# Cross-attention scores in float32r, with keys and queries split into high and low parts

**Trace summary.** One profiled execution on the slowest core, in us unless ns is written; L12 is line 12 of the kernel. 1 busy time (PEld: TensorE's weight loads), 2 busy tenths in 40 slices (PEclk: granted clock), 3 DMA queues, 4 the chain that ended last, 5 costly groups with the idle time before them and its releaser, 6 DMA issues.

```text
span 2308.4 us, 27121 instructions
## 1 busy us (share of the span) xinstructions
PE 2060.7 (89%) x9777; PEld 1351.1 (59%) x9777; DVE 1493.0 (65%) x2013; ACT 864.5 (37%) x1362; POOL 105.1 (5%) x166
## 2 busy tenths in 40 slices
PE   5999999999998798999999988987888888969997
PEld 3555555556565697777777745845555555534443
DVE  2899998776767448999997335534555551056664
ACT  2533333211120237888886213313444442021221
POOL 0000000110101030000001100001000000000000
PEclk9999999999999799999999997589999999979998
DMA  5556653623223138999996200040211200300000
GB/s 188 190 169 174 189 171 102 241 89 122 85 93 128 40 108 313 362 360 361 361 360 255 91 0 1 0 175 1 103 52 51 96 7 1 150 0 5 10 5 11
DMA packets 89051, 301.39 MB, mean 131 GB/s; under 512 B 11352, under 2 KB 30540, under 8 KB 70412
## 3 DMA queue, kind: packets, MB, share of 16 engines
q1 hardware_dynamic: 80620, 276.48, 33.4%
q0 software_dynamic: 8352, 23.87, 3.2%
HBM read 252.50 MB, written 47.81 MB: 130 GB/s over the span
## 4 chain that ended last, share of the span: by engine, by line
PE 69%; DVE 13%; issue 10%; ACT 5%; POOL 1%; DMA 1%; SPq 0%; ACTq 0%; DVEq 0%
PE PS L963 7%; PE PS L1063 6%; PE PS L836 6%; PE PS L745 5%; PE PS L756 4%; PE PS L859 3%; PE PS L1080 3%; DVE ARENA L1584 3%; PE PS L840 3%; DVE ARENA L1568 2%; PE PS L975 2%; PE PS L1035 2%; PE PS L890 2%; PE PS L1042 2%; PE PS L935 2%
## 5 line engine op out<-in xcount | busy, mean ns | idle before, releaser
L1754 DVE TENSOR_TENSOR SPLIT<-REST,SPLIT 128x1024 fp32r<-128x1024 f32 x244 | 295.1, 1224 | 32.3 <-ACT SPLIT L1214 20.2
L1214 ACT ACTIVATE SPLIT<-REST 128x1024 fp32r<-128x1024 f32 x244 | 256.1, 1059 | 60.5 <-PE PS L863 37.4
L1947 DVE TENSOR_REDUCE ARENA<-PS 100x1 f32<-100x722 f32 x128 | 116.4, 909 | 166.0 <-PE PS L963 165.5
L963 PE MATMUL PS<-ARENA 128*100 128x361 f32 x512 | 191.1, 498 | 5.0 <-issue 4.7
L1342 ACT ACTIVATE SQ<-PS,ARENA 100x722 f32<-100x722 f32 x128 | 110.4, 863 | 211.7 <-DVE ARENA L1947 211.7
L836 PE MATMUL PS<-SPLIT 128*128 128x512 f32 x640 | 172.9, 392 | 1.5 <-issue 1.5
L1063 PE MATMUL PS<-ARENA 128*128 128x512 f32 (+1 forms) x336 | 137.0, 569 | 0.7 <-ACT ARENA L1400 0.7
L836 PEld LDWEIGHTS PS<-SPLIT 128*128 128x128 f32 x640 | 121.2, 190 | 27.0 <-issue 1.8
L745 PE MATMUL PS<-ARENA 128*100 128x361 f32 x384 | 124.3, 475 | 4.9 <-ACT ARENA L1175 4.9
L679 PE MATMUL PS<-ARENA 128*128 128x512 f32 (+1 forms) x288 | 128.5, 592 | 0.0
L674 PE MATMUL PS<-ARENA 128*128 128x361 f32 x384 | 123.2, 466 | 0.0
(11 more groups left out here) (290 smaller groups left out, 3536.6 us busy)
## 6 DMA issues: line engine op xcount, KB each, us to landing
REST<-in_wcr SPq DMA_DIRECT2D x120, 1024.0 KB, 5.5
ARENA<-bc_rows SPq DMA_DIRECT2D x32, 800.0 KB, 5.7
ARENA<-in_ctxT SPq DMA_DIRECT2D x16, 1083.0 KB, 9.9
keys<-SQ SPq DMA_DIRECT2D x64, 180.5 KB, 6.0
ARENA<-keys SPq DMA_DIRECT2D x8, 1444.0 KB
ARENA<-values SPq DMA_DIRECT2D x8, 1280.0 KB
values<-SQ SPq DMA_DIRECT2D x35, 256.0 KB, 6.2
ARENA<-in_wf POOLq DMA_DIRECT2D x33, 256.0 KB, 3.3
```

The costliest lines, as they stand in the source:

```text
L963: last = pe.matmul(PS[0:L, 2 * (h % 2) + half, 0:SH], QBX[e][:, h // 4, h % 4, :], KX[e][:, h // 4, half * SH:(half + 1) * SH], start=True ...
L1214: act.activation(CHW[c % 4].rearrange("p j o -> p (j o)"), CR[slot][:, c % 2 * CW:(c % 2 + 1) * CW], ACT.Copy).then_inc(ck_high, 1)
L1754: v.tensor_tensor(CLW[c % 4].rearrange("p j o -> p (j o)"), CR[slot][:, c % 2 * CW:(c % 2 + 1) * CW], CHW[c % 4].rearrange("p j o -> p (j ...
```

**Timings so far.**

| | us |
|---|---|
| median of 3 runs (lowest to highest) | 2314.62 (2314.41 to 2315.04) |
| the profiled execution, own time | 2309.97 |
| its span | 2308.4 |
| PE busy in the span | 2060.7 (89%) |
| DVE busy | 1493.0 (65%) |
| ACT busy | 864.5 (37%) |
| POOL busy | 105.1 (5%) |

**Reference program.**

```python
q = (x @ Wq + bq) / sqrt(32)          # 8 x 100 x 512, 16 heads of 32
k, v = ctx @ Wk + bk, ctx @ Wv + bv   # 8 x 722 x 512
s = einsum('bhqd,bhkd->bhqk', q, k)
x = (softmax(s) @ v).reshape(8, 100, 512)
```

**Modification.** The key groups are reordered, so that keys and values alternate. For each key group ScalarE now writes two copies, one float32 and one rounded to float32r (KHI); VectorE subtracts the two into a float32r remainder (KLO); four DMAs store both parts. The scores of a head take four float32r products of 362 columns over 128 rows (two heads' high and low key parts): the high query with both halves of the keys, then the low query. The queries are split by ScalarE and VectorE, stored to HBM and loaded per sequence in the layout of the products; GpSimd's query copies are gone.

```diff
+        KHI, KLO = ([at(19200 + 1086 * w + 362 * j, SH, dt=F32R) for j in range(3)] for w in range(2))
 # ScalarE, a key group (n is the count of key groups before it)
+                    if n >= 3:
+                        act.wait_ge(low_ready, n - 2)
+                        act.wait_ge(s_kst[n % 3], keys_stored(n, n % 3))
-                    act.activation(kv_stage(g)[:, 0:SH], PS[:, kv_bank(g), 0:SH], ACT.Identity,
-                                   bias=col("bk", i // 2)).then_inc(kv_ev, 1)
+                    act.activation(KRAW[n % 3], PS[:, kv_bank(g), 0:SH], ACT.Identity, bias=col("bk", i // 2))
+                    act.activation(KHI[n % 3], PS[:, kv_bank(g), 0:SH], ACT.Identity, bias=col("bk", i // 2)).then_inc(kv_ev, 1)
 # VectorE, at the end of round i of the scan
+            def keys_low(i):
+                for g in range(ALL_KV - LATE):
+                    if (read_round(g) if g >= 6 else -1) == i and item(g)[1] is None:
+                        n = key(g)
+                        v.wait_ge(kv_ev, g + 1)
+                        if n >= 3:
+                            v.wait_ge(s_kst[n % 3], keys_stored(n, n % 3))
+                        v.tensor_tensor(KLO[n % 3], KRAW[n % 3], KHI[n % 3], ALU.subtract).then_inc(low_ready, 1)
...
                     output(i)
+                    keys_low(i)
 # stores of a key group
-                    sp.dma_start(kx_dram[b, :, first:first + SH], kv_stage(g)[:, 0:SH]).then_inc(s_kv[g % 6], 16)
+                    for w in range(2):
+                        if w:
+                            sp.wait_ge(low_ready, n + 1)
+                        for jp in range(2):
+                            src = (KHI, KLO)[w][n % 3][2 * DH * jp:2 * DH * (jp + 1), :].bitcast(F32)
+                            sp.dma_start(kz_dram[b, i // 2, w, :, :, jp, first:first + SH].rearrange("j d s -> (j d) s"),
+                                         src).then_inc(s_kst[n % 3], 16)
 # queries: split, stored, loaded
+                act.activation(QXH[:, n % KD, part], QX[:, n % KD, part], ACT.Copy).then_inc(qx_high, 1)
+                    v.tensor_tensor(QXL[:, m, part], QX[:, m, part], QXH[:, m, part], ALU.subtract).then_inc(qx_low, 1)
+                        sp.dma_start(qz_dram[hl, :, :, :, jp, part].rearrange("j d m t -> (j d) m t"),
+                                     src[2 * DH * jp:2 * DH * (jp + 1), :, part].bitcast(F32)).then_inc(s_qst, 16)
+            def load_queries(b, e):
+                for j in range(2):
+                    for hl in range(2):
+                        for w in range(2):
+                            rows = slice((2 * w + j) * DH, (2 * w + j + 1) * DH)
+                            sp.dma_start(QZ[e][rows, j, 2 * KD * L * hl:2 * KD * L * (hl + 1)].bitcast(F32).rearrange("d (h q) -> d h q", q=L),
+                                         qz_dram[hl, j, :, :, :, b * L:(b + 1) * L].rearrange("d m i q -> d (m i) q")).then_inc(s_qin[e], 16)
 # TensorE, scores of a head
-                for half in range(2):
-                    last = pe.matmul(PS[0:L, 2 * (h % 2) + half, 0:SH], QBX[e][:, h // 4, h % 4, :],
-                                     KX[e][:, h // 4, half * SH:(half + 1) * SH], start=True, stop=True)
+                m, j = h // 4, h % 4
+                for hl in range(2):
+                    head = (hl * 2 * KD + 2 * m + j // 2) * L
+                    for half in range(2):
+                        first = j // 2 * S + half * (SH - 1)
+                        last = pe.matmul(PS[0:L, 2 * (h % 2) + half, 0:SH + 1], QZ[e][:, j % 2, head:head + L],
+                                         KZ[e][:, m, first:first + SH + 1], start=(hl == 0), stop=(hl == 1))
 # GpSimd, per sequence
-                    for s in range(4):
-                        rows = slice(s * DH, (s + 1) * DH)
-                        pool.tensor_copy(QBX[e][rows, :, s, :], QX[rows, :, bass.ds(b * L, L)]).then_inc(qbx, 1)
```

More of the change, by code:

```diff
@@ L159, in program @@
         BCS = at(19648, T, rows=2 * N)
-        ALOG, AA, KEEP, INV, TINY = (at(20448 + 64 * j, KD, N) for j in range(5))
+        ALOG, AA, KEEP, INV, TINY = (at(36672 + 64 * j, KD, N) for j in range(5))
         sm = at(20800, 8, rows=N)
@@ L176, in program @@
         xkw, xvw = at(33600, KC, D), at(33600 + KC * D, KC, D)
-        STG = [SQ[:, :, :].rearrange("p k t -> p (k t)")[:, D * j:D * (j + 1)] for j in range(6)]
+        VSTG, KRAW = ([SQ[:, :, :].rearrange("p k t -> p (k t)")[:, first + n * j:first + n * (j + 1)] for j in range(3)]
+                      for first, n in ((0, D), (3 * D, SH)))
+        KHI, KLO = ([at(19200 + 1086 * w + 362 * j, SH, dt=F32R) for j in range(3)] for w in range(2))
         LATE_STG = [at(6400 + D * j, D) for j in range(6)]
-        kx_dram = nc.dram_tensor("keys", [B, P, KD * S], F32).ap()
+        kz_dram = nc.dram_tensor("split_keys", [B, KD, 2, 2, DH, 2, S], F32).ap()
+        qz_dram = nc.dram_tensor("split_queries", [2, 2, DH, KD, 2, T], F32).ap()
         vx_dram = nc.dram_tensor("values", [B, P, SJ * D], F32).ap()
-        s_x, s_consts, s_wa, s_dw = sem("x_loaded"), sem("consts_loaded"), sem("gate_weights_loaded"), sem("delta_w_loaded")
+        s_x, s_consts, s_wa, s_dw = sem("x_loaded"), sem("consts_loaded"), sem("gate_weights_loaded"), sem("delta_w_loaded_then_queries_stored")
         s_rows_out, s_bc = sem("bc_rows_stored"), [sem(f"bc_loaded_{e}") for e in range(4)]
-        s_kv, kv_full, kv_ev = [sem(f"kv_stored_{j}") for j in range(6)], sem("kv_bank_full"), sem("kv_bank_read")
-        gate_pe, gate_act, setup = sem("gate_product"), sem("gate_act"), sem("setup_dve")
+        s_vst, s_kst = [sem(f"values_stored_then_queries_loaded_{j}") for j in range(3)], [sem(f"keys_stored_then_loaded_{j}") for j in range(3)]
+        low_ready, kv_full, kv_ev = sem("key_low_parts"), sem("kv_bank_full"), sem("kv_bank_read")
+        gate_pe, gate_act, setup = sem("gate_product"), sem("gate_act"), sem("setup_dve_then_queries_low")
         dve = Count(sem("dve_done"))
         proj, proj_ev = sem("projected"), sem("projection_read")
-        sp_dve, sp_act = sem("softplus_dve"), sem("softplus_act")
+        sp_dve, sp_act = sem("softplus_dve"), sem("softplus_act_then_queries_high")
         ad_ready, ad_free = sem("decay_ready"), sem("decay_read")
@@ L219, in kv_bank, with item, key, value @@
             return (4 + g) % 8 if g < 8 else 4 + g % 4
[L221 to L227, removed]
+        def item(g):
+            b, i = g // NKV, g % NKV
+            if b == B - 1:
+                return (i, None) if i < 2 * KD else (None, i - 2 * KD)
+            if i < 2 * SJ:
+                return (None, i // 2) if i % 2 else (i // 2, None)
+            return i - SJ, None
+        def key(g):
+            return g // NKV * 2 * KD + item(g)[0]
+        def value(g):
+            return g // NKV * SJ + item(g)[1]
+        def value_stage(g):
+            return VSTG[value(g) % 3] if g < ALL_KV - LATE else LATE_STG[g - (ALL_KV - LATE)]
+        def values_stored(n, j):
+            return 16 * len(range(j, n, 3))
+        def keys_stored(n, j):
+            return 64 * len(range(j, n, 3))
         def sp_step(m):
@@ L372, in batches3 @@
             turn(None, None, B - 1, 1)
[L375 to L379, removed]
+        xqw, VT = at(18100, KD, D), at(23552, KD, L)
+        KZ = [at(5776 * e, KD, 2 * S, dt=F32R) for e in range(2)]
+        QZ = [at(11552 + 3200 * e, 2, 4 * KD * L, dt=F32R) for e in range(2)]
+        QXH, QXL = at(5776, KD, T, dt=F32R), at(14752, KD, T, dt=F32R)
+        QX = beside(34860, KD * T).rearrange("p (k t) -> p k t", k=KD)
+        AO2 = at(17952, KD, T)
         PX = [[SQf[0:L, (2 * q + i) * SJ * P:(2 * q + i + 1) * SJ * P] for i in range(2)] for q in range(2)]
[L381 to L384, removed]
+        PTX = [Rf[:, 0:4 * SJ * L].rearrange("p (j q) -> p j q", q=L), at(21152, 4 * SJ, L)]
+        RT16, RB, HEADS = at(39360, L, rows=H1), at(38960, KD, L), at(41266, KD, P, rows=H1)
+        VX = [at(24000 + 3072 * e, SJ, D) for e in range(2)]
+        w1x, w2x = at(30144, KD, 2 * D), at(34860, 2 * KD, D)
         SX = [at(41778 + 48 * e, 3, H1, rows=L) for e in range(2)]
@@ L388, in program, with score_halves @@
         ptx_act = sem("xprobs_read_act")
-        qx_read, qbx = sem("qx_read"), sem("qx_copied")
+        qx_read = sem("qx_read")
+        qx_high, highs_before = sp_act, 3 * KD
+        qx_low, lows_before = setup, 5
+        s_qst, stored_before = s_dw, 16
+        s_kin, kin_before = s_kst[0:2], [keys_stored(B * 2 * KD, j) for j in range(2)]
+        s_qin, qin_before = s_vst[0:2], [values_stored(B * SJ, j) for j in range(2)]
+        def score_halves(i):
+            flat = PS[0:L, 2 * i:2 * i + 3, :].rearrange("p a s -> p (a s)")[:, 0:2 * 513]
+            return flat.rearrange("p (a s) -> p a s", a=2)[:, :, 0:SH]
         x_full, x_free, nmx = sem("xscores_full"), sem("xscores_free"), sem("xneg_max")
@@ L500, in store_group @@
```

(115 more changed lines are left out.)

**After the run.** Change in run time: +0.46%.

The changed kernel takes 2324.09 us (median of 7 runs, 2319.61 to 2324.86) against 2314.62 us (7 runs, 2306.53 to 2315.04): the ratio is 1.0046, 95% interval 1.0034 to 1.0059. It is slower, by about 0.46%, and far less so than forecast. The profiled execution took 2324.08 us, its span is 2322.5 us, so spans differ by 14.1 us; that is more than the medians differ, because the traced execution of the kernel before was 4.65 us shorter than its median. The small net figure hides two large ones.

What follows compares the result with a forecast made beforehand. The prediction took VectorE as the scan's limit (busy 292.89 of 300 us) and TensorE as busiest in the cross attention (280.55 of 340 us). It summed 2314.6 + 33 + 4 + 2 + 3 to about 2356 us, range 2332 to 2382.

Steps and rivals of the forecast that it cites:

- VectorE's subtractions in the scan: Selective scan: 64 subtractions between rounds on VectorE, about 0.52 us each, add 33 us with next to nothing hiding them.
- Stalls for the key buffers: Scan, last batch's eight keys: three key buffers wait for the subtraction and four stores before rewriting, adding 4 us.
- The scores on TensorE: Cross attention: two float32 products a head, 600 ns, become four float32r, 640 ns; 5 us more, 2 us after waits.
- counter-case: Cross attention: float32r scores occupy TensorE much less, saving 0.3 us on each of 128 heads, 38 us; 2316 us or just under.
- GpSimd's copies: Cross attention: GpSimd's query copies go, but VectorE's maxima and ScalarE's exponentials stay; no separate saving in the sum.
- The entry: Cross attention's entry: queries split, stored and loaded before the first score, replacing short copies, add 3 us.

**Why the prediction was wrong.**

The main cause of the outcome is two large effects that nearly cancel. VectorE, which was busy through the selective scan, got 64 subtractions of 128x361 elements, and the scan with what follows it up to the next product ended 39.8 us later. The cross attention got 32.5 us shorter from its first to its last score, because the four score records of a head follow one another every 0.186 us on TensorE instead of every 0.304 us. The prediction had the first effect, at 37 us, and not the second; that the kernel came out slower, as forecast, rests on the first being a little larger. With 6 us of a lower clock elsewhere, the spans of the two traces differ by 14.1 us and the medians by 9.5 us.

**VectorE's subtractions in the scan: the mechanism right, the size some 4.5 us too large.** The prediction said 0.52 us each, 33 us in all, with next to nothing to hide them, since VectorE was busy for 292.89 of 300 us. Their records are 528 ns long, 33.1 us: the line through two rows of other lengths held. The Trainium skill has such a line too, "VectorE: DVE Perf Modes", section on the TRN2 errata: for an fp32 tensor_tensor add it gives (N + 151) / 0.96 ns, checked there at 512 and 2048 elements. For 361 elements its estimate is 533 ns, and for 8 elements 166 ns; the traces of these subtractions have 528 and 160, so it came within 4%, and the measurement decides. But a record's length is not what an operation costs the chain: VectorE's next operation starts 0.44 to 0.45 us after a subtraction, so 64 of them lengthened its sequence by about 28.5 us. With the subtraction cut to 8 columns, 0.08 us from start to start, the kernel took 2305.89 us, 18 us less than the changed kernel's 2324.09 us, although its stores and waits stayed.

**Stalls for the key buffers: 4 us forecast, 9 us measured.** The prediction allowed 4 us where the last keys follow one another and a buffer must wait for its stores. VectorE waited 4.9 us for the exponential (before: 0.1 us before that operation), each time after ScalarE had stood before a buffer that was being stored, and 4.0 us at the end for the last keys, for the same reason. During those last waits TensorE idled for 5.4 us, the granted clock up to the query product was 0.90 instead of 1.00, and the first products of the normalization took 7.4 instead of 5.6 us. Subtractions, waits and these products make 28.5 + 8.9 + 1.8 = 39.2 us of the 39.8. That the forecast's 37 us lies so near is in part chance: the subtractions were put too high and the waits too low. The chain that ended last shows the wait at the end of the scan in the changed kernel: store, copy, rounding, store again.

```profile
411.17 2.22 DMA split_keys<-SPLIT
...
413.49 0.56 ACT SQ L1217
414.06 0.46 ACT SPLIT L1218
...
416.29 2.20 DMA split_keys<-SPLIT
...
418.60 0.56 ACT SQ L1217
419.16 0.46 ACT SPLIT L1218
...
419.64 0.54 DVE SPLIT L1670
420.18 0.97 DVE R L1678 x2
421.15 0.04 issue
421.20 7.42 PE PS L115 x16
```

**The scores on TensorE: the step that failed.** The prediction counted "two float32 products of 361 columns a head" at 0.83 ns a column, 600 ns, against four of float32r at 640 ns, and so put 2 us more on the stage. The 0.83 ns a column was right for a record (0.84 measured), but the count was of instructions in the source, and the group's row in the trace of the kernel before has x512 for 128 heads: four records a head. One float32 product showed as two passes of 0.304 us each. So a head cost 4 x 0.304 = 1.22 us before, twice the forecast's 0.60, and 4 x 0.186 = 0.74 us after, where the forecast had 0.64. That the 373 ns of busy time a record went into the prediction's own counter-case, and not into the sum, shows that the row was read but its count was not. With two float32 products in place of the four float32r ones, and nothing else put back, the stage took 350.2 us from first to last score (316.7 in the changed kernel, 349.2 in the one before) and the kernel 2357.85 us, where the prediction had 2356. The sum was that of a kernel whose scores had gained nothing. The term that failed is this one, +2 us forecast and -32.5 us measured; the agreement to 2 us is in part chance, since the other terms are off by a few us each.

**The counter-case came nearer than the forecast.** The prediction named as the strongest way to the other side that the score products occupy TensorE much less in float32r. It had 0.3 us saved on each of 128 heads, 38 us, and 2316 us. The stage gave 32.5 / 128 = 0.25 us a head, out of 0.46 us of score busy time (58.7 / 128). The other part went to waits, 11.3 us more idle time of TensorE, and to a lower granted clock, 0.89 instead of 0.96, at which the other products took some 15 us longer. With the float32 products put back the granted clock was 0.95 again. With the low query's products left out, half of the four, the stage got another 21.8 us shorter and the kernel took 2306.88 us, so TensorE's work still set much of the stage's length.

**GpSimd's copies: right that they count for nothing.** Float32 scores without them took 350.2 us from first to last, with them, in the kernel before, 349.2 us. **The entry: right.** For the queries that are now split, stored and loaded before the first score the prediction allowed 3 us; from the query product to the first score it took 2.0 us more.

**Not foreseen: 6 us in a stretch that the change does not touch.** Layer 1's self-attention projections took 95.8 instead of 89.8 us, at a granted clock of 0.93 instead of 1.00 with the same instructions. The two traces, before and after:

```profile
1313.80:1403.60 89.80, 81.95 (x224) 40.86 (x224) 25.21 (x8) 12.84 (x25) 1.90 (x4) 1.00 0.00 0
```

```profile
1352.60:1448.40 95.80, 87.94 (x224) 43.45 (x224) 25.22 (x8) 12.85 (x25) 1.90 (x4) 0.93 0.00 0
```

Three variants of the changed kernel (float32 scores, subtractions of 8 columns, two score products a head) show 96.0 to 96.1 us there, so neither the scores nor the length of the subtractions makes it. Whether the change leads to the lower clock there, and by what, stays open. Of the kernel before there is one trace, of an execution 4.65 us shorter than its median; its granted clock over the whole span was 0.953, and 0.950 to 0.953 in twelve other executions, so it is not known whether those are as short there.

**What to carry to other kernels.**

Count a product's cost by the records of its row, not by the calls in the source: where the row has twice as many records as the loop has calls, each record is half a product, and a change of type that removes the second record is worth up to that much. Before work is put on an engine, look at its busy time in that very stage: VectorE's 65% over the kernel was 98% in the scan, and cutting the 64 subtractions down gave back 18 us. Read the cost from one operation's start to the next one's, and not from a record's length: 0.45 us here, where the record has 0.53. And a ring of buffers whose release includes a store stalls the engine that fills it, and whatever is behind in its queue: ScalarE stood 71 us before such buffers here.

**What the runs showed of the hardware.**

- A float32 product of 361 columns ran as two records, each following the last by 0.304 us (0.84 ns a column); a float32r product of 362 columns ran as one, each following the last by 0.186 us (0.51 ns a column). Both were read where the granted clock was 1.00, the higher of the two levels. The Trainium skill, "TensorE: Matmul & The Clock Gate", section Back-to-back issue gap, gives N / 2.4 + 2.5 ns as the gap of an isolated product at the higher clock; for 362 columns its estimate is 153 ns. The trace has some 30 ns more, and decides.
- The mean granted clock in the cross attention was 0.96 with float32 scores, 0.89 with four float32r products a head and 0.81 with two. The transposes, the same in all three, took 91.7, 94.7 and 105.3 us. With float32 scores put back into the changed kernel it was 0.95 and 91.7 us. So the work that was taken off TensorE gave back less than its own time, since the work that stayed became slower.
- The record of a subtraction of 128x8 elements is 160 ns long on VectorE, against 528 ns for 128x361. The next operation starts 0.08 us after the first and 0.44 to 0.45 us after the second, so in a row of operations without waits each cost about 0.08 us less than its record.
